# Second layer norm and attention scores moved into the third convolution's block loop

### What is the reference?

```python
def spline_conv(x, row, col, basis, idx, W, b):
    ...
    msg = jnp.einsum('es,eso->eo', basis, gathered)
    out = jax.ops.segment_sum(msg, row, num_segments=N)
    deg = jax.ops.segment_sum(jnp.ones_like(msg[:, 0]), row, num_segments=N)
    return out / jnp.maximum(deg, 1.0)[:, None] + b
...
h = jnp.maximum(_layernorm(x, axis=-1), 0.0)
x = x + _L0_gnn_ref(h, edge_index, edge_attr_3, ...)   # its last step: the third spline_conv
h = jnp.maximum(_layernorm(x, axis=-1), 0.0)
x = x + _L1_gnn_ref(h, ...)                            # begins with feat = h @ W_gat,
                                                       # el, er = feat . attn_l, feat . attn_r
```

### What was edited?

`second_norm` is gone. In the third convolution each engine has a `follow(...)` that does one step of the norm and scores of block b-1 at a fixed place (half, piece) of block b. VectorE does nine steps, each behind one of its spread pieces, the first behind piece 4 of the first half. ScalarE does the square root behind the eighth sum of the first half, and, behind the block's own sum, the copies and the store of the block's table rows from its own DMA queue. TensorE does one transpose and one product per block. The wait counts are those of `item - 1`, where `added` and `n_rowed` begin at 1. Behind the last block, all steps are done once more for it. Single buffers hold the new x, h, statistics and row tile. The bias and the score weights are made before the first block.

```diff
@@ -977,7 +997,51 @@
             dve.sem_inc(spread_made, 2 * pieces)
+            if moved is not None:
+                dve.wait_ge(n_loaded, 16 * 4)
+                dve.tensor_tensor(lifted_x[:, :, :], c.x[:, :, :], bc(bias3[:, :].unsqueeze(1), [P, NB, FEAT]), ALU.add)\
+                    .then_inc(n_ready, 1)
+                for k in range(2):
+                    dve.tensor_tensor(prod[:, k, :], wg[:, :], attn[:, k, :], ALU.mult).then_inc(n_ready, 1)
+                dve.wait_ge(n_ready, 3)
+                dve.tensor_reduce(score_w[:, :], prod[:, :, :].rearrange("p k (h f) -> p (k h) f", f=FEAT), X, ALU.add)\
+                    .then_inc(n_ready, 1)
+            def follow(k, item, at):
+                if moved is None:
+                    return
+                mean, var, rstd = stat[:, 0:1], stat[:, 1:2], stat[:, 2:3]
+                if at == (0, 4):
+                    dve.wait_ge(added, item + 2)
+                    dve.wait_ge(n_rowed, item * 5 + 1)
+                    dve.scalar_tensor_tensor(new_x[:, :], conv_out[:, bass.ds(k, 1), :].rearrange("p b f -> p (b f)"),
+                                             c.rdeg[:, bass.ds(k, 1)],
+                                             lifted_x[:, bass.ds(k, 1), :].rearrange("p b f -> p (b f)"),
+                                             ALU.mult, ALU.add).then_inc(n_seq, 1)
+                elif at == (0, 5):
+                    dve.wait_ge(n_seq, item * 7 + 1)
+                    dve.tensor_reduce(mean, new_x[:, :], X, ALU.add).then_inc(n_seq, 1)
+                elif at == (0, 6):
+                    dve.wait_ge(n_seq, item * 7 + 2)
+                    dve.tensor_scalar(mean, mean, -1.0 / FEAT, None, ALU.mult).then_inc(n_seq, 1)
+                elif at == (0, 7):
+                    dve.wait_ge(n_seq, item * 7 + 3)
+                    dve.tensor_scalar(dev[:, :], new_x[:, :], mean, None, ALU.add).then_inc(n_seq, 1)
+                elif at == (1, 0):
+                    dve.wait_ge(n_seq, item * 7 + 4)
+                    dve.tensor_tensor(square[:, :], dev[:, :], dev[:, :], ALU.mult).then_inc(n_seq, 1)
+                elif at == (1, 1):
+                    dve.wait_ge(n_seq, item * 7 + 5)
+                    dve.tensor_reduce(var, square[:, :], X, ALU.add).then_inc(n_seq, 1)
+                elif at == (1, 2):
+                    dve.wait_ge(n_seq, item * 7 + 6)
+                    dve.tensor_scalar(var, var, 1.0 / FEAT, EPS, ALU.mult, ALU.add).then_inc(n_var, 1)
+                elif at == (1, 6):
+                    dve.wait_ge(n_std, item + 1)
+                    dve.reciprocal(rstd, rstd).then_inc(n_seq, 1)
+                elif at == (1, 7):
+                    dve.wait_ge(n_seq, item * 7 + 7)
+                    dve.wait_ge(n_rowed, item * 5 + 1)
+                    dve.tensor_scalar(new_h[:, :], dev[:, :], rstd, 0.0, ALU.mult, ALU.max).then_inc(n_normed, 1)
...
@@ -991,6 +1055,8 @@
                                           bc(rin[:, q, w, 0:feats].unsqueeze(3), [P, 2, feats, WN]), ALU.mult)\
                             .then_inc(spread_made, 1)
                         dve.wait_ge(spread_made, (m + 2) * pieces + k + 1)
+                        if not (isinstance(b, int) and b == 0):
+                            follow(b - 1, item - 1, (q, k))
             with dve.Fori(0, n) as o:
-                with dve.Fori(0, NB) as b:
+                for q in range(2):
+                    body(0, o * NB, q)
+                with dve.Fori(1, NB) as b:
                     for q in range(2):
                         body(b, o * NB + b, q)
+                for k in range(2 * pieces):
+                    follow(NB - 1, o * NB + NB - 1, divmod(k, pieces))
                 offsets.step(dve, o)
...
+            def follow(item, k, at):
+                if moved is None:
+                    return
+                if at == (2, 0):
+                    pe.wait_ge(n_normed, item + 1)
+                    pe.wait_ge(n_copied, item + 1)
+                    pe.transpose(turn_ps[0:FEAT, 0:P], new_h[:, :], c.ident[:, :]).then_inc(n_turned, 1)
+                    pe.wait_ge(n_copied, item + 2)
+                    pe.wait_ge(n_rowed, item * 5 + 1)
+                    pe.matmul(score_ps[:, 0:2 * HEADS], h_t[:, :], score_w[:, :], start=True, stop=True).then_inc(n_scored, 1)
+
+            if moved is not None:
+                pe.wait_ge(n_ready, 4)
 
             def body(b, item, q):
...
@@ -1107,14 +1193,47 @@
 
             n = pe.value_load(c.passes[0], min_val=1, max_val=EP // P)
             with pe.Fori(0, n) as o:
-                with pe.Fori(0, NB) as b:
+                for q in range(2):
+                    body(0, o * NB, q)
+                after(0, o * NB)
+                with pe.Fori(1, NB) as b:
                     for q in range(2):
                         body(b, o * NB + b, q)
                     after(b, o * NB + b)
+                    follow(o * NB + b - 1, b - 1, (2, 0))
+                for k in range(2 * pieces + 1):
+                    follow(o * NB + NB - 1, NB - 1, divmod(k, pieces))
 
         @block.scalar
         def _(act):
             act.sem_inc(taken, BANKS)
+
+            def follow(k, item, at):
+                if moved is None:
+                    return
+                if at == (0, 7):
+                    act.wait_ge(n_var, item + 1)
+                    act.activation(stat[:, 2:3], stat[:, 1:2], ACT.Sqrt).then_inc(n_std, 1)
+                elif at == (2, 0):
+                    act.wait_ge(n_turned, item + 1)
+                    act.activation(h_t[:, :], turn_ps[0:FEAT, 0:P], ACT.Copy).then_inc(n_copied, 1)
+                    act.wait_ge(n_stored, item * 16 + 16)
+                    act.activation(c.x[:, bass.ds(k, 1), :].rearrange("p b f -> p (b f)"), new_x[:, :], ACT.Copy)\
+                        .then_inc(n_rowed, 1)
+                    act.activation(c.h[:, bass.ds(k, 1), :].rearrange("p b f -> p (b f)"), new_h[:, :], ACT.Copy)\
+                        .then_inc(n_rowed, 1)
+                    act.activation(row[:, 0:FEAT], new_h[:, :], ACT.Copy).then_inc(n_rowed, 1)
+                    act.wait_ge(n_scored, item + 1)
+                    act.activation(c.elr[:, bass.ds(k, 1), :].rearrange("p b f -> p (b f)"), score_ps[:, 0:2 * HEADS],
+                                   ACT.Copy).then_inc(n_rowed, 1)
+                    act.activation(row[:, FEAT:GW], score_ps[:, 0:HEADS], ACT.Copy).then_inc(n_rowed, 1)
+                    act.wait_ge(n_rowed, item * 5 + 6)
+                    act.dma_start(d.gat_table[bass.ds(k * P, P), :], row[:, :]).then_inc(n_stored, 16)
+
+            if moved is not None:
+                act.sem_inc(n_copied, 1)
+                act.sem_inc(n_rowed, 1)
...
 
@@ -1142,17 +1263,26 @@
                         hat_sides(act, c, pos[:, q, :, :], hat[:, q, :, :, :], sides[:, q, :, :, :], bend[:, :, :], bent,
                                   m + 1, sides_made)
 
-                make_sides(0, 0)
-                with act.Fori(0, NB - 1) as b:
+                def block_of(b):
                     make_sides(b, 1)
                     take_sums(b, 0)
-                    make_sides(b + 1, 0)
+                    if not (isinstance(b, int) and b == NB - 1):
+                        make_sides(b + 1, 0)
                     take_sums(b, 1)
                     take_block(b)
-                make_sides(NB - 1, 1)
-                take_sums(NB - 1, 0)
-                take_sums(NB - 1, 1)
-                take_block(NB - 1)
+                    if not (isinstance(b, int) and b == 0):
+                        follow(b - 1, o * NB + b - 1, (2, 0))
+
+                make_sides(0, 0)
+                block_of(0)
+                with act.Fori(1, NB - 1) as b:
+                    block_of(b)
+                block_of(NB - 1)
+                for k in range(2 * pieces + 1):
+                    follow(NB - 1, o * NB + NB - 1, divmod(k, pieces))
+            if moved is not None:
+                act.wait_ge(n_stored, n * (NB * 16) + 16)
+                act.sem_inc(n_act_turn, 1)
 
 
-def second_norm(nc, c, d, sem):
...
@@ -1839,10 +1885,9 @@
             phase(flow_conv, "c2", 0, d.hid_table, HID, HID, HID, d.stn2_w, hid[:, :, :], None)
             phase(conv_to_hidden, "h2", hid[:, :, :], d.stn2_b, None)
             phase(move_table, hid)
+        c.elr = sb("elr", [P, NB, 2 * HEADS])
         c.sum3 = sb("sum3", [P, NB, FEAT])
         phase(flow_conv, "c3", 1, d.feat_table, 36, FEAT, FEAT, d.conv_w, c.sum3[:, :, :], d.move)
-        c.elr = sb("elr", [P, NB, 2 * HEADS])
-        phase(second_norm)
         c.acc = sb("acc", [P, NB, P + HEADS])
         phase(attention_flow, out)
```

More of the change, by code:

```diff
@@ L860, in flow_conv @@
     pair = 2 * WN * feats
+    if moved is not None:
+        n_act_turn = sem("n2_act_turn")
+        n_loaded, n_seq, n_ready, n_var, n_std, n_normed, n_turned, n_copied, n_scored, n_rowed, n_stored = (
```

(29 more changed lines are left out.)

### What does the profiler show before the change?

The page is one execution under the profiler, slowest core; times in us unless marked ns, Lnnn a source line. Parts: engine busy times, 40 slices in busy tenths (PEclk is TensorE's granted clock), DMA queues, the critical chain, the costliest instruction groups (busy, mean ns, idle before and its releaser), DMA issues. The chain is left out here.

```text
span 11850.3 us, 214063 instructions
## 1 busy us (share of the span) xinstructions
PE 7192.3 (61%) x56370; PEld 6417.8 (54%) x56370; DVE 6817.8 (58%) x17009; ACT 2858.3 (24%) x8254; POOL 7366.2 (62%) x7211
## 2 busy tenths in 40 slices
PE   3477777763555388888888635555555534554545
PEld 2366666653555377777777524444444424444545
DVE  9866666653444466666666526666666424444444
ACT  0022222211111134333333313333333201111111
POOL 5177777770000088888888337777777277777774
PEclk9977787776777699999999758888888667777777
DMA  1200000007111144444444234444444212222222
GB/s 43 75 26 3 3 3 3 3 4 16 20 19 20 36 97 94 95 92 95 94 94 94 44 34 64 65 64 64 64 64 65 31 47 61 56 56 61 56 60 51
DMA packets 1765107, 603.41 MB, mean 51 GB/s; under 512 B 1572467, under 2 KB 1706131, under 8 KB 1764816
## 3 DMA queue, kind: packets, MB, share of 16 engines
q1 hardware_dynamic: 1087616, 309.85, 13.6%
q0 software_dynamic: 249376, 274.29, 11.1%
q10 hardware_dynamic: 428080, 18.87, 3.1%
HBM read 429.15 MB, written 172.95 MB: 51 GB/s over the span
## 5 line engine op out<-in xcount | busy, mean ns | idle before, releaser
L1085 PE MATMUL c_acc<-c_spread_sb,c_basis_sb 128*125 128x256 f32 (+1 forms) x12544 | 2416.2, 354 | 1427.8 <-ACT c_sums L1124 871.4
L1085 PEld LDWEIGHTS c_acc<-c_spread_sb,c_basis_sb 128*125 128x125 f32 x12544 | 2079.7, 208 | 1722.8 <-ACT c_sums L1124 1059.7
L1476 POOL DMA_INDIRECT at_ring<-gat_table,at_place x1568 | 1649.5, 1052 | 697.0 <-issue 696.7
L898 POOL DMA_INDIRECT c_ring<-hid_table,c_at x1568 | 1690.3, 1078 | 478.8 <-issue 441.0
L600 POOL DMA_INDIRECT rec<-rk_rec,rk_place x1568 | 1595.0, 1017 | 528.7 <-issue 489.4
L898 POOL DMA_INDIRECT c_ring<-feat_table,c_at x1568 | 1620.0, 1033 | 478.5 <-issue 445.0
L990 DVE TENSOR_TENSOR c_spread_sb<-c_mark,c_rin 128x512 f32<-128x512 f32 (+1 forms) x3136 | 1746.2, 557 | 60.3
L1124 ACT ACTIVATE c_sums<-c_acc 125x512 f32<-125x512 f32 (+1 forms) x3136 | 1467.6, 489 | 1040.5 <-PE c_acc L1085 1013.6
L1722 PE MATMUL at_acc_ps<-at_prod,ident 128*128 128x128 f32 x8036 | 1017.6, 294 | 1065.3 <-DVE at_prod L1635 1065.3
L1722 PEld LDWEIGHTS at_acc_ps<-at_prod,ident 128*128 128x128 f32 x8036 | 1008.5, 210 | 1078.0 <-issue 1078.0
L893 POOL COPY c_at<-dst_at 128x16 uint32 (+3 forms) x147 | 59.3, 403 | 1786.8 <-POOLq L1802 1786.2
(11 more groups left out here) (351 smaller groups left out, 9106.9 us busy)
## 6 DMA issues: line engine op xcount, KB each, us to landing
c_rin<-rows SPq DMA_DIRECT2D x3136, 42.0 KB
c_rin<-rows SPq DMA_DIRECT2D x3136, 20.0 KB
rows<-c_ring POOLq DMA_DIRECT2D x392, 128.0 KB
rows<-rk_blank SPq DMA_DIRECT2D x112, 252.0 KB
rows<-c_ring POOLq DMA_DIRECT2D x196, 144.0 KB
rows<-at_ring SPq DMA_DIRECT2D x196, 144.0 KB, 1.8
rec<-rk_rec,rk_place POOLq DMA_INDIRECT x1568
c_ring<-hid_table,c_at POOLq DMA_INDIRECT x1568
```

The source lines that it names most:

```text
L898: pool.indirect_dma_start(out=ring[:, u, j, :], out_offset=None, in_=table, in_offset=bass.IndirectOffsetOnAxis(ap=at[:, h, u, j:j + 1], a ...
L1085: last = pe.matmul(acc[pp % BANKS][:, (w % 2) * WN * feats:(w % 2 + 1) * WN * feats], basis[:, q, w, :, :].rearrange("p a b -> p (a b)"), ...
L1476: pool.indirect_dma_start(out=ring[:, u, j, :], out_offset=None, in_=d.gat_table, in_offset=bass.IndirectOffsetOnAxis(ap=place[:, u, j:j + ...
```

### What were the times without the change?

| | before |
|---|---|
| time, median of 3 | 11,842.17 us |
| profiled execution: its time / span | 11,852.01 / 11,850.3 us |
| GpSimd (POOL) busy | 7,366.2 us, 62% |
| TensorE (PE) busy | 7,192.3 us, 61% |
| VectorE (DVE) busy | 6,817.8 us, 58% |
| ScalarE (ACT) busy | 2,858.3 us, 24% |

### What was predicted before the run?

VectorE's serial halves, with waits on ScalarE, were to bound a block at 34.6 us instead of 22.9: 1,147 us more, 130 us off, 11,842 + 1,017 = 12,859 us; set slightly lower at 12,820 us, range 12,500 to 13,080.

### What happened to the run time?

The edit cost 7.3% of the run time.

The changed kernel takes 12,702.68 us (median of 8 runs, 12,689.75 to 12,724.1) against 11,840.94 us before: the ratio is 1.0728, 95% interval 1.0716 to 1.074. It is 7.3% slower. The time lies inside the predicted range of 12,500 to 13,080 us.

The account below looks back on a forecast made before the run.

Parts of the forecast that it names:

- The first wait: Third convolution, first half: VectorE waits from 3.9 us for block b-1's sum, at 12.8 us, plus 2 us row copies; half 21.1 us.
- The wait for the root: Third convolution, second half: VectorE waits for ScalarE's square root until about 9.5 us in; the half takes about 13.5 us.
- The period before: Third convolution before the change: a block takes about 22.9 us, from two halves starting on VectorE 11.45 us apart.
- What was removed: Stage from the last block's sum to the next stage's first issue: 141 us, about 12 us stays, gain about 130 us.
- The sum: Whole kernel: 98 x (34.6 - 22.9) = 1,147 us more, 130 us off: 11,842 + 1,017 = 12,859 us.
- The other side: Third convolution: waits cost only VectorE's idle time, 2.6 us a half: 11,712 us; faster by over 0.2% had chance 0.06.

### Why was the prediction right, and which of its terms were off?

**Cause.** The change made VectorE wait inside the third convolution's block for results that ScalarE can only deliver late in the same block. Nine small steps of the norm of block b-1 are put between VectorE's pieces of block b. The first, behind the fifth spread of the first half, waits for the sum of block b-1 and for the row copies of block b-2. ScalarE writes both only after the hat sides (ScalarE's part of the basis) of the half that VectorE has just begun, eight sums, and the product with the weights on TensorE (the mix). The rest of block b's spreads and its basis stand behind this step in VectorE's program and ran behind it in the trace (the step at 8514.86, the next spread at 8515.03), so they wait too, and so do the loads: their queue waited for spreads for 504.7 us of the stretch from 7,500 to 9,000 us. A block took 23.45 us before, at the gathers' pace, and 33.45 us after. The gathers themselves went on as before: the last one was stored at 9,196 us, 1,105 us before the last block's sum, so they no longer set the pace. With both waits taken away (the new x without the convolution's sum, no root) and the other added work kept, the kernel took 11,669 us. With the whole computation kept and VectorE's steps moved to later places, where their inputs are ready or nearly so, it took 11,710 us, against 12,703 us as changed and 11,841 us before. These two runs show that the places of the waits, and not the added work, cost the time.

**The first wait is the main part.** Forecast: VectorE stands from 3.9 us into the first half until about 14.8 us, and the half takes 21.1 us. Measured: the step began 13.9 us in on the mean of the 96 blocks that hold it, and the half took 19.05 us on the mean of 97. With this wait alone taken away the kernel took 11,894 us, so it is worth 6.7% of the time. The term was 2 us a block too large, in two places. The sum came 12.65 us in, as forecast (12.8), but the row copies ended 1.04 us behind it and the step began 1.3 us behind it, instead of 2 us. And what followed the wait took 5.2 us, not 6.3 (5.1 and 1.2 for four small steps): before the change the same spreads and basis took 5.0 us, with 0.43 us of waiting for the hat sides among them, so the small steps added far less than 1.2 us.

**The wait for the root.** Forecast: the root is there about 9.5 us into the second half, which takes 13.5 us. Measured: the step behind it began 10.7 us in, and the half took 14.40 us. The forecast left out that ScalarE loads another function table ahead of the root, 1.28 us in each block, which lies on this wait; with a copy in place of the root the wait fell by 1.39 us and the kernel took 12,522 us. Without the root and its wait it took 12,355 us.

**The period before.** 22.9 us was read from two halves that stood next to each other; the mean of 97 periods is 23.45 us. The block that was read is a typical one (the median is 22.85 us), but a few blocks took up to 32.5 us. That is the third term that was off, by 0.55 us a block.

**What was removed.** Forecast: of the 141 us between the last sum and the next stage's first issue, 130 us go. Measured: they fell from 141.2 to 7.7 us, by 133.5 us, so this term was right. The last block itself took 15.0 us longer to its sum (40.3 us from its first half, instead of 25.2), which leaves 118.5 us. The stage began 8.6 us earlier; in the kernels run here that begin varied from 7,009 to 7,025 us, so it can't be credited to the change.

**The sum.** Forecast: 1,147 us more in 98 blocks. Measured: 970 us in 97 periods and 15 us in the last block, 985 us. Three terms make up the 162 us between them to within 5 us: 98 x (21.1 - 19.05) = 201 us and 98 x 0.55 = 54 us too much, 98 x (14.40 - 13.5) = 88 us too little. The forecast of 12,820 us was 117 us above the measured 12,703 us. It was also set 39 us below its own sum of 12,859 us, on the remark that some estimates may overlap. So the waits and their order were right, and the closeness of the number is in part luck, since errors of both signs met.

**The other side.** The prediction named one way to a faster kernel: if the waits cost only time in which VectorE is idle anyway, the time is 11,712 us. That did not happen, since VectorE was idle for 2.6 us per half before the change, and the waits are 9.95 and 4.82 us. With the same work at other places the kernel took 11,710 us. That the two numbers agree so closely is in part chance, as VectorE still waited 3.3 us a block for the sum and the rows there, and the gathers didn't set the pace.

**TensorE's clock.** It was not a term of the forecast. In the stretch of 7,500 to 9,000 us the granted clock fell from 0.82 to 0.63 (1.0 is the level of 2.4 GHz, 0.5 that of 1.2 GHz). In two neighbouring blocks after the change (start and end, length, busy us of PE, PEld, DVE, ACT, POOL, then granted clock, DMA share, GB/s):

```profile
8437.67:8472.23 34.56, 18.84 (x137) 16.98 (x136) 16.59 (x49) 12.39 (x39) 27.14 (x29) 0.60 0.34 53
8472.23:8503.01 30.78, 15.22 (x137) 13.56 (x136) 16.58 (x48) 12.33 (x39) 24.09 (x26) 0.72 0.39 58
```

After the change TensorE stood idle for 4.9 us on the mean (440.5 us in 90 waits, 7,500 to 9,000 us) until a new basis was there, and the group of 16 products behind it took 3.77 us, as in the row below. Before the change it waited 1.0 us there (58.2 us in 57 waits), and such a group, as the one at 9179.45, took 2.01 us; but slow groups were there too, as the one at 9187.85, which took 3.78 us behind 6.39 us of idle time.

```profile
8502.10 3.77 PE L1169 MATMUL c_acc<-c_spread_sb,c_basis_sb 128*125 128x128 f32 x16 [4.82 <-DVE c_basis_sb L1072]
```

The products and the mix lie on the path to the sum and to the root. The 74 block periods at 0.60 took 34.17 us on the mean, the 11 at 0.72 took 30.83 us. So the clock enlarges the loss, but most of it is there without it: 30.83 us is still 7.4 us above the period before. And it didn't start the waits, since without them it was 0.84.

**The tables.** The Trainium skill, "ScalarE: Activation LUTs", section "Table sets: the hidden batching unit", says that cheap functions such as relu, copy and abs are in every set. The trace agrees for the last block: its hat sides (relu and abs) at 10283.17 and its root at 10288.90 ran with no load between them. Inside the loop over the blocks between the first and the last there were still two loads a block (96 of each), one ahead of the root and one ahead of the hat sides. With a copy in place of the root, none was left in the loop. The load ahead of the hat sides fell into time in which ScalarE waited for VectorE anyway: in one block it ended at 8516.79, and the hat sides began at 8523.54.

### What carries over to other kernels?

Before work of item b-1 is put between the pieces of item b, read from the timeline when its inputs are ready on the producing engine, and check what that engine does first: here ScalarE wrote the sum 12.8 us after VectorE had begun the half, and the step stood at 3.9 us. The same nine steps behind the pieces and the basis of the second half turned a loss of 7.3% into a gain of 1.0% (0.8 to 1.2%). Where a step has two conditions, remove both in the experiment: with the wait for the sum gone, the wait for the row copies, which read the single buffer of the new x, alone kept the whole wait (12,723 us).

### What was not expected of the hardware?

A table load took 1.28 us each time, and ahead of the root it began 0.02 us behind the sum before it (8497.31 plus 0.38, load at 8497.71). The root began 1.30 us after the load did. The last two rows are the block's other load and the hat sides behind it:

```profile
8497.31 0.38 ACT L1243 ACTIVATE c_sums<-c_acc 125x256 f32<-125x256 f32 x1 [0.47 <-PE c_acc L1169]
8497.71 1.28 ACT L1216 ACT_TABLE_LOAD   x1
8499.01 0.20 ACT L1216 ACTIVATE n_stat<-n_stat 128x1 f32<-128x1 f32 x1
...
8515.51 1.28 ACT L649 ACT_TABLE_LOAD   x1 [0.93 <-ACT n_row L1229]
...
8523.54 0.61 ACT L649 ACTIVATE c_hat<-c_pos,knots 128x48 f32<-128x48 f32 x2 [6.75 <-DVE c_pos L1112]
```

The Trainium skill, "ScalarE: Activation LUTs", section "What ACT_TABLE_LOAD costs", has 1283 ns for the load and about 1380 ns of drain beside it. The first figure agrees; at this place the switch took 1.32 us from the end of the sum to the root, so no such drain shows, and the measurement decides. Ahead of the other load of a block, ScalarE was idle for 0.93 us, and its queue issued the store of the rows in that time; whether any of it belongs to the switch is not shown.
